# Transformer kernel: a weight's maximum in pieces behind the attention masks, maxima over partitions through TensorE, an early root table, and one normalisation in place of two

**Trace summary.** How to read it: one execution, slowest core, us unless ns; L and a number is a source line. 1 busy time by engine, 2 the same in 40 slices (tenths; PEclk the granted TensorE clock), 3 DMA queues, 4 the chain that set the end, 5 groups by cost and what they waited for, 6 DMA issues and landing times. The chain is left out here.

```text
span 2204.6 us, 44095 instructions
## 1 busy us (share of the span) xinstructions
PE 1985.2 (90%) x17797; PEld 1099.9 (50%) x17800; DVE 1588.8 (72%) x2802; ACT 1030.5 (47%) x1454; POOL 652.1 (30%) x689
## 2 busy tenths in 40 slices
PE   6799999999589667999999999999999999667898
PEld 2455555555346323455555555555555555433643
DVE  4699999999673563587777777777777776635676
ACT  2699898989412442233333333333333333300453
POOL 3254445443312130133333323333333332213000
PEclk9899999999595787999999999999999999988899
DMA  4332333232042101000000000000000000120300
GB/s 144 97 81 71 91 97 78 70 95 59 29 167 78 77 5 54 21 22 3 21 22 22 22 22 22 22 22 22 22 22 22 12 11 2 49 72 0 124 34 19
DMA packets 40138, 106.16 MB, mean 48 GB/s; under 512 B 19328, under 2 KB 21632, under 8 KB 33792
## 3 DMA queue, kind: packets, MB, share of 16 engines
q1 hardware_dynamic: 39936, 103.35, 15.2%
HBM read 75.42 MB, written 1.05 MB: 35 GB/s over the span
## 5 line engine op out<-in xcount | busy, mean ns | idle before, releaser
L1449 POOL TENSOR_SCALAR a1c_p_hi<-a1c_pf 128x512 f16<-128x512 f32 x272 | 201.1, 740 | 665.5 <-ACT a1c_pf L1505 623.1
L1311 PE MATMUL PS<-a_x_hi,w_next 128*128 128x512 f16 x1088 | 281.1, 381 | 8.2 <-POOL a1c_v_lo L1439 5.8
L1321 PE MATMUL PS<-w_next,a_x_hi 128*128 128x512 f16 x1088 | 278.9, 378 | 0.0
L1474 ACT ACTIVATE a1c_k_hi<-PS 128x512 f16<-128x512 f32 x136 | 81.2, 597 | 328.3 <-PE PS L1311 328.3
L383 POOL TENSOR_SCALAR a0c_p_hi<-a0c_r 128x1024 f16<-128x1024 f32 x128 | 154.6, 1208 | 265.9 <-DVE a0c_r L483 263.0
L1481 ACT ACTIVATE a1c_v_hi<-PS 128x512 f16<-128x512 f32 x136 | 81.5, 599 | 259.3 <-PE PS L1321 206.2
L488 DVE TENSOR_TENSOR a0c_p_lo<-a0c_r,a0c_p_hi 128x1024 f16<-128x1024 f32 x128 | 201.9, 1577 | 0.9 <-POOL a0c_p_hi L383 0.9
L1654 DVE TENSOR_TENSOR a1c_p_lo<-a1c_pf,a1c_p_hi 128x512 f16<-128x512 f32 x272 | 198.5, 731 | 5.2 <-POOL a1c_p_hi L1449 5.2
L1505 ACT ACTIVATE a1c_pf<-PS,a_maskc 128x512 f32<-128x512 f32 x256 | 174.9, 685 | 48.0 <-PE PS L1816 38.3
L1597 DVE CUSTOM_DVE_ANT_0 a1c_junk<-PS,a1c_maskr 128x512 bf16<-128x512 f32 x256 | 175.8, 687 | 18.8 <-DVE a1c_ctop L1597 0.5
L483 DVE TENSOR_TENSOR a0c_r<-PS,a0c_r 128x1024 f32<-128x1024 f32 x128 | 155.3, 1213 | 33.3 <-ACT a0c_r L429 33.2
(11 more groups left out here) (359 smaller groups left out, 4594.3 us busy)
## 6 DMA issues: line engine op xcount, KB each, us to landing
a_cf<-in_ctxT SPq DMA_DIRECT2D x16, 1024.0 KB, 5.2
a0c_ks<-a0c_k_hi SPq DMA_DIRECT2D x128, 128.0 KB, 2.4
a1c_cf<-in_ctx SPq DMA_DIRECT2D x16, 1024.0 KB, 4.8
a0c_ks<-a0c_k_lo SPq DMA_DIRECT2D x64, 128.0 KB, 2.3
f_w<-in_w SPq DMA_DIRECT2D x4, 1024.0 KB, 9.0
f_w<-in_w SPq DMA_DIRECT2D x1, 4096.0 KB, 19.8
s1q_w<-in_L1a_wT SPq DMA_DIRECT2D x3, 1024.0 KB, 7.6
qw_raw<-in_w_gate SPq DMA_DIRECT2D x1, 2816.0 KB, 9.6
```

The source lines that it names most:

```text
L1311: mm = nc.tensor.matmul(out, wk[i][:, k, f * P:(f + 1) * P], (x_hi, x_lo)[j][e][:, k, :], start=(step == 0), stop=(step == 11))
L1321: mm = nc.tensor.matmul(out, (x_hi, x_lo)[j][e][:, k, t * P:(t + 1) * P], wv[i][:, k, group * BANK:(group + 1) * BANK], start=(step == 0), ...
L1449: nc.gpsimd.tensor_scalar(p_hi[:, v % 4, :], pf[:, v % 2, :], 1.0, 0.0, ALU.mult, ALU.add)\
```

**Timings so far.**

| What | Value |
|---|---|
| Time, median of 3 runs | 2206.13 us (2199.14 to 2206.55) |
| Profiled execution: its time, its span | 2206.75 us, 2204.6 us |
| TensorE busy, share of the span | 1985.2 us, 90% |
| VectorE busy, share of the span | 1588.8 us, 72% |
| Mean granted TensorE clock | 0.94 |
| Maximum of `w_up` on VectorE (L902) | 6.02 us, from 662.14 us |
| Maximum of `w_down`, then its four shifts on ScalarE | 6.02 us from 728.00 us, 5.92 us from 734.53 us |
| Four roundings of `w_down` on GpSimd | 5.64 us from 736.25 us |

**Reference program.**

```python
def _layernorm(x, axis=-1, eps=1e-05):
    m = jnp.mean(x, axis=axis, keepdims=True)
    v = jnp.var(x, axis=axis, keepdims=True)
    return (x - m) / jnp.sqrt(v + eps)
# linear attention, as causal prefix sums; 16 heads of 32
kv_prefix = jnp.cumsum(kv, axis=2)
numer = jnp.einsum('bhnd,bhnde->bhne', q, kv_prefix)
# quantised feed-forward, QMAX = 127
def _act_fake_quant(x, clip_factor):
    scale = jax.nn.sigmoid(clip_factor) * jnp.max(jnp.abs(x)) / QMAX
    return jnp.clip(_ste_round(x / scale), -QMAX - 1.0, QMAX) * scale
def _weight_fake_quant(w):
    scale = jnp.max(jnp.abs(w), axis=1, keepdims=True) / QMAX
    return jnp.clip(_ste_round(w / scale), -QMAX - 1.0, QMAX) * scale
xq = _act_fake_quant(x, clip_x[0])
gate = jnp.einsum('bsh,ih->bsi', xq, _weight_fake_quant(w_gate))
up = jnp.einsum('bsh,ih->bsi', xq, _weight_fake_quant(w_up))
h = _act_fake_quant(jax.nn.silu(gate) * up, clip_down[0])
out = jnp.einsum('bsi,hi->bsh', h, _weight_fake_quant(w_down))
# entry of the second cross-attention: latents = _layernorm(x), then
ln = layernorm(latents, ln_l_g, ln_l_b)
q = ln @ Wq
```

**Patch.** Four things are changed.

- Linear attention: VectorE takes the maxima of `w_up` two tiles at a time, a piece behind each of the first six masks, and its inverse behind the sixth.
- Quantised feed-forward: the maximum over partitions is found by a transpose of the column of maxima into a row of PSUM, a VectorE maximum along the row, and a product with a row of ones that spreads the result over the partitions, in place of the GpSimd reduction. TensorE does this between two turns of `w_up` and again between two turns of `w_down`; the turns of `w_down` use two banks in place of three.
- Feed-forward entry: ScalarE computes one root of a constant ahead of the first copies, so that the table of the root is loaded there.
- Second entry: one normalisation with the variance term v(1+eps)+eps^2 stands for two, its affine loads go into its own block, and the small constants and `x_lo` are computed by VectorE in the block of the query product, ahead of `q_lo`.

```diff
-def layer_norm(nc, g, name, src, z, zT=None, affine=None, loads=(), clear=None, turns=None, copies=None):
+def layer_norm(nc, g, name, src, z, zT=None, affine=None, ready=None, twice=False, loads=(), clear=None, turns=None, copies=None):
...
-                nc.vector.tensor_scalar(veps[:], mv[:, :, 1], EPS, None, ALU.add).then_inc(var_done, 1)
+                if twice:
+
+                    nc.vector.tensor_scalar(veps[:], mv[:, :, 1], 1.0 + EPS, EPS * EPS, ALU.mult, ALU.add)\
+                        .then_inc(var_done, 1)
+                else:
+                    nc.vector.tensor_scalar(veps[:], mv[:, :, 1], EPS, None, ALU.add).then_inc(var_done, 1)
...
-                    qw.largest(dve, "w_up", 0, FT0)
-                    qw.inverse(dve, "w_up")
                     dve.wait_ge(tri_in, 16)
                     for n in range(B * KT):
...
+                        if n < 6:
+                            qw.largest(dve, "w_up", 2 * n, min(2 * n + 2, FT0))
+                        if n == 5:
+                            qw.inverse(dve, "w_up")
...
         def gate_copies(act, part):
+            if part == 0:
+                nc.scalar.activation(root[:], qw.round[:], ACT.Sqrt)
...
-                pool.wait_ge(top_done, 1)
-                nc.gpsimd.partition_all_reduce(tops[:, 0:1], top[:, 0:1], P, reduced_max).then_inc(all_done, 1)
...
-                pool.wait_ge(top_done, 2)
-                nc.gpsimd.partition_all_reduce(tops[:, 1:2], top[:, 1:2], P, reduced_max).then_inc(all_done, 1)
...
+                    dve.wait_ge(row_done, i + 1)
+                    nc.vector.tensor_reduce(peak[:, c], g.PS[0:1, i, 0:P], AX.X, ALU.max).then_inc(peak_done, 1)
                     dve.wait_ge(all_done, i + 1)
-                    one(nc.vector.scalar_tensor_tensor(out=s_act[:, c], in0=tops[:, c], scalar=1.0 / 127.0,
+                    one(nc.vector.scalar_tensor_tensor(out=s_act[:, c], in0=g.PS[:, i, BANK - 1:BANK], scalar=1.0 / 127.0,
...
+                def over_partitions(i):
+
+                    pe.wait_ge(top_done, i + 1)
+                    nc.tensor.transpose(g.PS[0:1, i, 0:P], top[:, i:i + 1], g.ident[:]).then_inc(row_done, 1)
+                    pe.wait_ge(ones_set, 1)
+                    pe.wait_ge(peak_done, i + 1)
+                    nc.tensor.matmul(g.PS[:, i, BANK - 1:BANK], ones[0:1, :], peak[:, i:i + 1], start=True, stop=True)\
+                        .then_inc(all_done, 1)
+
+                for i in range(6):
                     if i >= 4:
                         pe.wait_ge(qw.copied, FT0 + i - 3)
                     qw.turn(g, pe, "w_up", i, 4 + i % 4)
+                over_partitions(0)
+                for i in range(6, FT0):
+                    pe.wait_ge(qw.copied, FT0 + i - 3)
+                    qw.turn(g, pe, "w_up", i, 4 + i % 4)
...
-                for i in range(FT0):
-                    if i >= 3:
-                        pe.wait_ge(qw.copied, 2 * FT0 + i - 2)
-                    qw.turn(g, pe, "w_down", i, i % 3)
+                for i in range(5):
+                    if i >= 2:
+                        pe.wait_ge(qw.copied, 2 * FT0 + i - 1)
+                    qw.turn(g, pe, "w_down", i, (0, 2)[i % 2])
+                over_partitions(1)
+                for i in range(5, FT0):
+                    if i >= 2:
+                        pe.wait_ge(qw.copied, 2 * FT0 + i - 1)
+                    qw.turn(g, pe, "w_down", i, (0, 2)[i % 2])
...
-                layer_norm(nc, g, "a1l1", g.x, z1, loads=[(wq[:].rearrange("p k n -> p (k n)"), d["L1x_wq"], wq_in)])
-                layer_norm(nc, g, "a1l2", z1, z2, lT, affine=(gl, bl))
...
+            layer_norm(nc, g, "a1in", g.x, z, lT, affine=(gl, bl), ready=(affine_in, 32), twice=True,
+                       loads=[(gl[:], d["L1x_gl"], affine_in), (bl[:], d["L1x_bl"], affine_in),
+                              (wq[:].rearrange("p k n -> p (k n)"), d["L1x_wq"], wq_in),
+                              (cols[:, 0, :], d["L1x_gx"], cols_in), (cols[:, 1, :], d["L1x_bx"], cols_in),
+                              (mask8[:], d["maskcol"], cols_in)])
```

More of the change, by code:

```diff
@@ L115, in _ @@
                 if zT is not None:
+                    if ready is not None:
+                        dve.wait_ge(*ready)
                     for k in (2, 3):
@@ L133, in _ @@
                 if zT is not None:
+                    if ready is not None:
+                        act.wait_ge(*ready)
                     for k in (0, 1):
@@ L967, in quantised_ffn_0 @@
         clip, clip_in = m.sb("clip", [P, 2]), m.sem("clip_in")
+        root = m.sb("root", [P, 1])
         def gate_turns(pe):
@@ L981, in quantised_ffn_0 @@
                    + [(raw[:, i, :], d[n], raw_in[i]) for i, n in enumerate(("L1x_wk", "L1x_wv"))])
+        row_done, peak_done = m.sem("row_done"), m.sem("peak_done")
         cexp, c1, csig = m.sb("cexp", [P, 2]), m.sb("c1", [P, 2]), m.sb("csig", [P, 2])
-        top, tops, s_act, inv = m.sb("top", [P, 2]), m.sb("tops", [P, 2]), m.sb("s_act", [P, 2]), m.sb("inv", [P, 2])
+        top, peak, s_act, inv = m.sb("top", [P, 2]), m.sb("peak", [1, 2]), m.sb("s_act", [P, 2]), m.sb("inv", [P, 2])
         zt, y = z, z
@@ L996, in quantised_ffn_0 @@
         downs, y_done, x_done = m.sem("downs"), m.sem("y_done"), m.sem("x_done")
-        reduced_max = bass.bass_isa.ReduceOp.max
         with nc.Block() as block:
@@ L1043, in _ @@
                 for i in range(5):
-                    qw.keep(g, act, "w_down", i, i % 3)
+                    qw.keep(g, act, "w_down", i, (0, 2)[i % 2])
                 for i in range(FT0):
                     if i + 5 < FT0:
-                        qw.keep(g, act, "w_down", i + 5, (i + 5) % 3)
+                        qw.keep(g, act, "w_down", i + 5, (0, 2)[(i + 5) % 2])
                     act.wait_ge(hc_done, i + 1)
@@ L1123, in _ @@
                     qw.turn(g, pe, "w_up", i, 4 + i % 4)
+                over_partitions(0)
+                for i in range(6, FT0):
+                    pe.wait_ge(qw.copied, FT0 + i - 3)
+                    qw.turn(g, pe, "w_up", i, 4 + i % 4)
+                pe.wait_ge(scale_done, 1)
                 for b in range(B):
@@ new lines, in context_attention_1 @@
+            z, gl, bl = s.sb("z", [P, B, D]), s.sb("gl", [P, KT]), s.sb("bl", [P, KT])
+            cols, mask8 = s.sb("cols", [P, 2, KT]), s.sb("mask8", [P, NCH * NT], U8)
+            affine_in, cols_in, made = s.sem("affine_in"), s.sem("cols_in"), s.sem("made")
+            layer_norm(nc, g, "a1in", g.x, z, lT, affine=(gl, bl), ready=(affine_in, 32), twice=True,
[3 more added lines that the diff above has]
+                              (mask8[:], d["maskcol"], cols_in)])
@@ L1295, in _ @@
                 def _(dve):
[L1296 to L1299, removed]
+                    nc.vector.memset(negones[:], -1.0).then_inc(made, 1)
+                    nc.vector.tensor_tensor(ident2[:], g.identb[:, 0:DH], g.identb[:, DH:P], ALU.add).then_inc(made, 1)
+                    dve.wait_ge(cols_in, 48)
+                    nc.vector.tensor_scalar(gx[:], cols[:, 0, :], X_SCALE, None, ALU.mult).then_inc(made, 1)
+                    nc.vector.tensor_scalar(bx[:], cols[:, 1, :], X_SCALE, None, ALU.mult).then_inc(made, 1)
+                    nc.vector.tensor_scalar(maskc[:], mask8[:], -MASKED, MASKED, ALU.mult, ALU.add).then_inc(made, 1)
                     dve.wait_ge(x_hi_done, 1)
@@ L1304, in _ @@
                                                    op1=ALU.subtract).then_inc(x_lo_done, 1)
+                    for f in range(FT):
+                        dve.wait_ge(hi_done, f + 1)
+                        nc.vector.tensor_tensor(q_lo[:, :, f, :], qf[:, f, :].rearrange("p (b n) -> p b n", b=B),
+                                                q_hi[:, :, f, :], ALU.subtract).then_inc(lo_done, 1)
         def mm_keys(out, e, f):
```

**Effect.** The kernel now needs 2.5% less time.

The changed kernel takes 2148.24 us (median of 4 runs, 2146.28 to 2149.88). The kernel before, timed beside it, takes 2202.64 us (median of 4, 2197.87 to 2206.55). The ratio is 0.9753, with a 95% interval of 0.9736 to 0.9771. The profiled execution has a span of 2146.7 us against 2204.6 us, 57.9 us less, at a mean granted clock of 0.957 against 0.94. The profiled execution of the kernel before was itself 4.1 us above its median (2206.75 us), so the two traces differ by more than the medians, which are 54.4 us apart.

A forecast was written before the change was run, and what follows sets the result against it. It took the changed part as short stages bound by the chain between engines and TensorE's clock. Terms 28 + 1.5 + 10.5 + 0.3 + 1.5 + 9.9 + 2 = 54, from 2206 to 2152 us; it predicted 2154, range 2142 to 2177.

The forecast's parts named there:

- 28 us for the linear attention: Linear attention: removing TensorE's 4.56 us idle time holds the full clock; 4.6 + 24.9 us, less some 1.5, gives 28.
- a like mixture of wide and narrow matmuls: Linear attention should hold the full clock, since self-attention's 512-column scores and 33-column outputs keep 1.00 once there.
- The forecast's rival: Linear attention: narrow matmuls let the clock fall anyway; first term 4 to 13 us, time 2168 to 2178; one chance in four.
- The output projection's transposes and product: Output projection: transposes at the full clock give 1.5 us more; its end stays with w_down's maximum, shift and rounding.
- The maxima over partitions: Feed-forward: GpSimd waits of 6.42 and 8.45 us go, TensorE rounds cost about 1.5 each; 5 and 5.5 us gained.
- the root table's 0.2: Feed-forward entry: loading the root table early was to give 0.3 us.
- The shorter idle times there: At both maxima over partitions: shorter TensorE idle time may keep the clock up, 1.5 us in sum.
- The second entry: Second cross-attention's entry: loses its set-up block and one normalisation, 9.9 us, all on the path.
- `x_lo`: Query block of the second cross-attention: x_lo leaves the block's end, 2 us gained.
- just in time: Second entry: the query weights, issued earlier too, should land just in time for the query product.

**Why the prediction was right, and where its terms were off.**

The main cause of the gain is TensorE's clock in the linear attention. In the kernel before, VectorE took the maximum of `w_up` (6.02 us) ahead of the first mask, TensorE sat idle for 4.56 us, and its granted clock went from 1.00 to 0.50 and stayed there for the 49.7 us of scores and outputs that followed. The stretches of the kernel before on both sides of the idle time (us, busy time by engine, granted clock, DMA share, GB/s):

```profile
660.00:665.00 5.00, 3.83 (x9) 1.25 (x7) 3.95 (x4) 2.89 (x5) 1.82 (x3) 1.00 0.31 84
665.00:670.00 5.00, 0.56 (x3) 0.56 (x3) 4.93 (x6) 5.00 (x9) 4.35 (x8) 0.89 0.47 192
670.00:680.00 10.00, 10.00 (x31) 6.90 (x30) 1.97 (x3) 7.72 (x11) 7.41 (x12) 0.50 0.13 29
```

In the changed kernel the maximum runs in six pieces behind the masks, TensorE doesn't idle, the clock stays at 1.00, and the stage takes 28.3 us in place of 57.1. Two runs show that it is the idle time and not the pieces. With the whole maximum put back into the changed kernel, the time is 2178.49 us in place of 2148.24, with the 4.56 us and the clock of 0.50 back. With the kernel before left as it was but for five useless products in the idle time, it fell from 2201.37 to 2177.36 us, at a clock of 1.00 in the stage: 24.0 us although the first output began no earlier (669.67 against 669.44).

The page "TensorE: Matmul & The Clock Gate" of the Trainium skill, section "What's actually happening", puts it so: the default is the throttled clock, "and activity releases the throttle"; its section "HAM oscillation — how this bites in real kernels" tells of waits that bring the slow clock back. The traces agree with the second, with 4.56 us of idle time before 49.7 us at 0.50. They bear out the first only in part: in those 49.7 us TensorE was busy without a break, 10.00 us of ten from 670 to 680, and the clock stayed at 0.50; the measurement decides, so a busy TensorE alone did not bring the full clock back here.

Point by point:

- The forecast was 28 us for the linear attention: 4.6 of idle time and half of 49.7, less 1.5 at the start. It measured 28.8 us. It argued from self-attention, where a like mixture of wide and narrow matmuls keeps 1.00. The full clock held as forecast, but the likeness is partial: of the 69 matmuls there between 2050 and 2060 us, 20 are transposes of 128 columns, which the linear attention hasn't, and the clock there had risen ahead of the first narrow output (0.50 from 2036 to 2040, 1.00 from 2042 to 2043.9, first output at 2043.92). What shows the step is the run with the idle time filled, not the analogy. The forecast's rival, that narrow outputs bring the clock down by themselves, fell: between 670 and 690 us the clock is 1.00 with the same mixture that ran at 0.50 before.
- The output projection's transposes and product were to give 1.5 us: 1.4.
- The maxima over partitions were to give 5 and 5.5 us: 5.0 and 5.7 between the points on both sides of them, the root table's 0.2 in the first. With GpSimd's reductions put back, the changed kernel takes 2161.38 us, 13.1 more.
- The shorter idle times there were to keep the clock up in both places, 1.5 us in sum. This step was half wrong: the gate and up products got nothing, as they still begin at half the clock behind short transposes with 0.7 us between them. The stretch up to the hidden maximum took 30.70 us against 30.25, within the 30.25 to 31.01 of all six traces. The last product gained 1.5 (18.90 us from the scale to the last row of x, against 20.42), but not surely by the change: three traces have the new maxima over partitions, and it took 18.90 in the changed kernel and with the old entry put back, but 20.27 with the maximum of `w_up` put back whole. What decides it stays open.
- The second entry was to give 9.9 us and `x_lo` 2: 9.8, and 2.2 from the last `q_lo` to the next part's first load (872.30 to 875.46 against 819.28 to 820.25). With the old entry put back the changed kernel takes 2159.01 us, 10.8 more. The query weights landed about 0.8 us before the product began, as forecast "just in time".
- Not in the forecast were some 4 us by which the two profiled executions differ: the query product reached the full clock 1.5 us earlier (its start to its last `q_lo` 32.1 us before, 30.6 after), and the next part was 2.7 us shorter, most of it in its first chunk, where the clock before was 0.74 from 885 to 890 us and after is 1.00 from 830 to 835. These hang on when the clock rises, which no part of the change aims at, and they are no more than executions differ by: over the six traces the first stretch took 29.0 to 32.1 us (30.5 in the kernel before with its idle time filled, whose entry is the old one), and from the first context load to the end, the same code in all, it took 1324.5 to 1329.1 us.
- The forecast time of 2154 us is 5.8 us above the measured one. Some 3.5 us of that are its starting point: it subtracted from 2206 us, the median of three runs, and the same kernel measured 2202.64 and 2201.37 later. Another 2 us are that the sum gave 2152 and 2154 was put down, without a reason given. The change itself was summed to 54 us, and it measured 54.4 by the medians. That the sum meets it so closely is in part luck, as single executions of one kernel differ by several us.

The maximum over partitions on GpSimd is 0.38 us of work; what it costs is in front of it. The timeline of the kernel before, VectorE's column maximum and GpSimd's two reductions (start us, us, engine, line, work, idle time before it):

```profile
750.70 2.29 DVE L1069 TENSOR_REDUCE f_top<-f_z 128x1 f32<-128x2048 f32 x1 [1.05 <-PEq L90]
...
759.20 0.38 POOL L1004 PARTITION_ALL_REDUCE f_tops<-f_top  x1 [8.33 <-issue]
...
798.13 0.38 POOL L1017 PARTITION_ALL_REDUCE f_tops<-f_top  x1 [6.08 <-issue]
```

The profile puts both idle times down to "issue", but the first still holds VectorE's maximum, which ends at 752.99; the reduction began 6.2 us after that. So counted, from the moment when its input and GpSimd were both ready, the reduction began 6.2 and 6.1 us late in the kernel before, 5.8 and 5.9 with TensorE's idle time filled, and 8.0 and 5.9 with the reductions put back into the changed kernel. The page "GPSIMD Engine Reference" of the Trainium skill, section "2.1 Instruction dispatch", says that the first call of newly loaded code pays about 6 us with no instruction of its own in the profile. The traces agree in size in five of the six cases, though the second call pays it too; that the idle time is a code load isn't shown by them. The same loss stands behind the second reduction as well: the next GpSimd operation in a later block, `x_hi`, began 6.9 us after the query product in the kernel before (847.06 against 840.20), and together with it in the changed kernel (both 788.69).

**What to carry to other kernels.**

Where a slow preparation stands ahead of a matmul stage, price it not only by its wait but by the clock of the whole stage behind it: read the granted clock on both sides of the idle time, and cut the preparation into pieces that fit behind the first steps. Where it can't be cut, even useless matmuls in the idle time can win it back (24 us for 4.5 us of work here). Compare traces with the spread between executions in mind: a stretch that the change doesn't touch differed by up to 4.7 us between two of them here. In this kernel a small reduction over partitions on a chain was cheaper through TensorE (1.3 us and whatever turn stands ahead of it, 1.9 and 2.8 us from the end of VectorE's maximum to the scale) than through a GpSimd operation that is called once or twice (6.7 and 8.4 us from the same point, with 0.4 us of work in them).

**What the runs showed of the hardware that was not expected.**

- One idle time of 4.56 us decided 49.7 us of work: with it the mixture of scores and outputs stayed at 0.50 to its end, without it the same instructions stayed at 1.00 to theirs. Neither level moved while the mixture ran.
- A GpSimd reduction over partitions can delay not only itself but the next ordinary GpSimd operation: with the reductions put back, `x_hi` began at 807.34, 7.7 us after the query product, and VectorE's `x_lo` waited 9.11 us for it. Beside the query product it cost nothing there. Behind the first reduction no such delay is seen: the next operation began 8.3 us after the first activation scale with the reduction on GpSimd (759.68 to 767.95 in the kernel before) and 8.2 us after it without (724.69 to 732.93 in the changed kernel), where it waits for VectorE.
- A small VectorE operation that ran beside a GpSimd one took much longer: `ident2`, 128x64 bf16, took 0.13 us alone and 1.80 us beside GpSimd's `x_hi` (788.83 in the changed kernel), about the 1.90 us of `x_hi` itself. With the reductions put back `x_hi` came late, and `ident2` in the same place took 0.13 us again. It was off the path too.
